# Rotated queries and keys of two heads stacked on 128 partitions, with rewritten engine orders, in a distance-kernel attention block

### Which function is being tuned?

```python
def attention(x, Wq, Wk, Wv, Wo, ...):            # x: 8 x 512 x 256, H = 16 heads, DH = 64, complex
    q, k, v = (cproj(W) for W in (Wq, Wk, Wv))    # z = x @ W, real and imaginary halves
    phase = complex(cos(t * om), sin(t * om))     # om = concat(omega, -omega), by token t
    qr, kr = q * phase, k * phase
    E = exp(clip(-mu * |t_i - t_j|, -30, 0))
    s = real(einsum('bihd,bjhd->bhij', qr, conj(kr)))
    V = sigma_sq / (2 mu) * (1 - E*E) + eta_sq + gamma_sq
    maha = max(|q_i|^2 + E*E * |k_j|^2 - 2 * E * s, 0) / V
    logits = coef * log1p(maha / nu) - 0.5 * DH * log(V)      # causal
    out = softmax(logits) @ v                     # complex v
    return concat(out.real, out.imag) @ Wo
x = x + layernorm(attention(layernorm(x)))
x = x + layernorm(ffn(layernorm(x)))              # silu(gate) * up, hidden 768
```

### What does the change do?

- **Stacking.** `qk` is laid out by part: one tile holds the real parts of both heads (head 0 on partitions 0 to 63, head 1 on 64 to 127), another the imaginary parts. `rotated` is four instructions of 128 partitions a group. A head's scores are two 64-row products that add up in PSUM, on the rows where the head lies. `scores(g, n)` makes tile n of both heads at once, into `ps[0]` and `ps[1]`: four products, real parts first.
- **Orders.** The loop is replaced by lists for groups 1 to 6 and by written-out lists for group 0 and group 7. k is projected, rotated and normed ahead of q; the k projection of group g+2 starts in step g. Tiles go n by n with both heads. ScalarE does all eight `log` of a group and then all eight `exp`. `low_qk` moves from VectorE to GpSimd. `ek` has four buffers, not two.
- **Values.** `values(g)` is made in step g ahead of the first `attend(g)`, which now stands at the end of step g. `values(1)` is made in the opening.
- **Loads.** q, k weights and v weights are loaded apart (`load_weights`, `load_v`) and SP's list is written out. The feed-forward weights are issued by GpSimd behind its last `decay_norm` of group 7.
- **Opening.** The small vector work on the heads' parameters is reordered, the first projections start with the high halves, most `keep_busy` products there are gone, and the stored rotary tables are computed at three different places of ScalarE's list (k = 2 before the first `log`, k = 3 directly ahead of it, k = 4 after the last `exp` of group 0).

```diff
             def load_weights(g):
-                sp.dma_start(w_raw[:, g % 2, :, :], wqkv_d[g]).then_inc(w_in[g % 2], 16)
+                if g >= 2:
+                    sp.wait_ge(wqk_lo, 2 * g - 2)
+                sp.dma_start(w_raw[:, g % 2, QK, :], wqkv_d[g][:, QK, :]).then_inc(w_in[g % 2], 16)
+
+            def load_v(g):
+                if g >= 2:
+                    sp.wait_ge(wv_lo, g - 1)
+                sp.dma_start(w_raw[:, g % 2, V, :], wqkv_d[g][:, V, :]).then_inc(v_in[g % 2], 16)
 
             def load_decay(g):
+                sp.wait_ge(f_dve, counts(g - 1)[8])
...
+            load_v(1)
             load_weights(1)
...
+            load_rope(2)
+            load_rope(3)
+            load_v(3)
+            load_decay(2)
+            load_weights(4)
+            load_wo(0)
+            load_wo(1)
+            store_rope(1)
+            load_v(4)
+            load_decay(3)
+            load_rope(4)
+            load_weights(5)
+            load_rope(5)
+            load_wo(2)
+            load_decay(4)
...
+            def rotated(g, z, part):
+
+                pool.wait_ge(mul_dve, counts(g)[8] + 4 * z + 3 + part)
+                if z == K and part == 0 and g >= 2:
+                    pool.wait_ge(s_rdy, counts(g)[8] - 8)
+                pool.tensor_tensor(qk[:, g % 2, 2 * z + part, :], rm[:, (RC, RS)[part], :], rm[:, (IS, IC)[part], :],
+                                   ALU.add if part else ALU.subtract).then_inc(rot_pool, 1)
+
...
+            def load_ffn():
+                for w, w_d in ((wgt, wg_d), (wut, wu_d), (wdt, wd_d)):
+                    pool.dma_start(w, w_d).then_inc(ffn_in, 16)
...
+            for g in range(1, G - 1):
+                decay_norm(g, 1, 0)
+                if g >= 2:
+                    low_v(g)
+                decay_norm(g, 1, 1)
+                decay_norm(g, 2, 0)
+                sum_squares(g + 1, K)
+                rotated(g + 1, K, 0)
+                decay_norm(g, 2, 1)
+                decay_norm(g, 3, 0)
+                low_qk(g + 1, Q)
+                decay_norm(g, 3, 1)
+                if g < 6:
+                    low_qk(g + 2, K)
+                rotated(g + 1, K, 1)
+                sum_squares(g + 1, Q)
+                rotated(g + 1, Q, 0)
+                rotated(g + 1, Q, 1)
+                decay_norm(g + 1, 0, 0)
+                decay_norm(g + 1, 0, 1)
+            low_v(7)
...
+            load_ffn()
...
+            def scores(g, n):
+                c, w = counts(g), width(n)
+                if n == 0:
+                    pe.wait_ge(rot_pool, c[4] + 4)
+                if n == 0 and g == 0:
+                    pe.wait_ge(rot_dve, 2)
+                    pe.wait_ge(sq_act, c[4] + 4)
+                pe.wait_ge(x_dve, c[8] + HH * n)
+                for part in range(2):
+                    for hh in range(HH):
+                        row = slice(hh * DH, (hh + 1) * DH)
+                        last = mm(ps[hh][:, 0:w], qk[row, g % 2, 2 * Q + part, TILES[n] * P:(TILES[n] + 1) * P],
+                                  qk[row, g % 2, 2 * K + part, 0:w], start=(part == 0), stop=(part == 1))
+                        if part:
+                            last.then_inc(s_rdy, 1)
...
-                mm(ps[n % 2][:, 0:w], qk[:, g % 2, hh, TILES[n] * P:(TILES[n] + 1) * P], qk[:, g % 2, HH + hh, 0:w],
-                   start=True, stop=True).then_inc(s_rdy, 1)
...
+            for g in range(1, G - 1):
+                scores(g, 1)
+                turn(g - 1, 0, 3)
+                if g >= 2:
+                    out_project(g - 2, 1, 0)
+                norms_k(g + 1)
+                attend(g - 1, 0, 2)
+                turn(g - 1, 1, 0)
+                scores(g, 2)
+                project(g + 1, Q, 0)
+                attend(g - 1, 0, 3)
+                project(g + 1, Q, 1)
+                turn(g - 1, 1, 1)
+                scores(g, 3)
+                if g >= 2:
+                    out_project(g - 2, 1, 1)
+                turn(g - 1, 1, 2)
+                attend(g - 1, 1, 0)
+                norm_q(g + 1)
+                turn(g - 1, 1, 3)
+                attend(g - 1, 1, 1)
+                out_project(g - 1, 0, 0)
+                if g >= 2:
+                    values(g, 0, turned=counts(g - 1)[8] + 7)
+                if g < 6:
+                    project(g + 2, K, 0)
+                attend(g - 1, 1, 2)
+                scores(g + 1, 0)
+                if g >= 2:
+                    values(g, 1, turned=counts(g - 1)[8] + 8)
+                attend(g - 1, 1, 3)
+                turn(g, 0, 0, behind=g)
+                out_project(g - 1, 0, 1)
+                if g < 6:
+                    project(g + 2, K, 1)
+                turn(g, 0, 1, behind=g)
+                attend(g, 0, 0)
+                turn(g, 0, 2)
+                attend(g, 0, 1)
...
+            act.preload_act_table_set("natural_log")
+            keep_values(0, 1)
+            keep_norm_k(0, 0)
+            high_qk(2)
+            keep_norm_k(0, 1)
+            rope_sines(3)
+            square(1, K, 0)
+            log(0, 0, 0)
+            square(1, K, 1)
+            exp(0, 0, 0)
+            log(0, 1, 0)
...
+            for g in range(1, G - 1):
+                log(g, 0, 0)
+                keep_turned(g - 1, 0, 3)
+                keep_norm_k(g + 1, 0)
+                log(g, 1, 0)
+                log(g, 0, 1)
+                keep_norm_k(g + 1, 1)
+                log(g, 1, 1)
+                square(g + 1, Q, 0)
+                log(g, 0, 2)
+                keep_turned(g - 1, 1, 0)
+                keep_y(g - 1, 0)
+                square(g + 1, Q, 1)
+                log(g, 1, 2)
+                keep_turned(g - 1, 1, 1)
+                log(g, 0, 3)
+                log(g, 1, 3)
+                keep_turned(g - 1, 1, 2)
+                exp(g, 0, 0)
+                exp(g, 0, 1)
+                keep_turned(g - 1, 1, 3)
+                if g < 6:
+                    square(g + 2, K, 0)
+                if g >= 2:
+                    keep_values(g, 0)
+                high_v(g + 1)
+                if g < 5:
+                    high_qk(g + 3)
+                exp(g, 0, 2)
+                exp(g, 0, 3)
+                if g >= 2:
+                    keep_values(g, 1)
+                keep_y(g - 1, 1)
+                keep_turned(g, 0, 0)
+                exp(g, 1, 0)
+                keep_turned(g, 0, 1)
+                if g < 6:
+                    square(g + 2, K, 1)
+                exp(g, 1, 1)
+                exp(g, 1, 2)
+                keep_turned(g, 0, 2)
...
+            for g in range(1, G - 1):
+                distance(g, 0, 0)
+                decay(g, 0, 1)
+                distance(g, 0, 1)
+                rotate(g + 1, K, IS)
+                if g >= 2:
+                    add_output(g - 2, 0, 1)
+                rotate(g + 1, K, IC)
+                decay(g, 1, 0)
+                distance(g, 1, 0)
+                decay(g, 1, 1)
+                distance(g, 1, 1)
+                if g >= 2:
+                    add_output(g - 2, 1, 0)
+                logits(g, 0, 0)
+                decay(g, 2, 0)
+                decay(g, 2, 1)
+                distance(g, 2, 0)
+                distance(g, 2, 1)
+                inverse(g - 1, 1)
+                rotate(g + 1, Q, RC)
+                logits(g, 0, 1)
+                rotate(g + 1, Q, RS)
+                decay(g, 3, 0)
+                distance(g, 3, 0)
+                decay(g, 3, 1)
+                rotate(g + 1, Q, IS)
+                logits(g, 0, 2)
+                distance(g, 3, 1)
+                if g >= 2:
+                    add_output(g - 2, 1, 1)
+                logits(g, 0, 3)
+                bounds(g + 1)
+                rotate(g + 1, Q, IC)
+                logits(g, 1, 0)
+                add_output(g - 1, 0, 0)
+                logits(g, 1, 1)
+                if g < 6:
+                    rotate(g + 2, K, RC)
+                logits(g, 1, 2)
+                inverse(g, 0)
+                if g < 6:
+                    rotate(g + 2, K, RS)
+                decay(g + 1, 0, 0)
+                logits(g, 1, 3)
+            distance(7, 0, 0)
+            decay(7, 0, 1)
+            add_output(5, 0, 1)
+            distance(7, 0, 1)
```

More of the change, by code:

```diff
@@ L48 @@
 OWN = 2
+K, Q = 0, 1
 ROPES = H // 4
@@ L646, in norm_q, with first_norm_q @@
                 last.then_inc(nq_rdy, 1)
-            def values(c, g, half):
-                pe.wait_ge(pt_act, c[8] - 1 + half)
+            def first_norm_q():
+                pe.wait_ge(sq_act, counts(0)[4] + 4)
+                for i in range(NT):
+                    for a in range(2):
+                        last = mm(py[:, i * HH:(i + 1) * HH], sq[:, Q, a, i * P:(i + 1) * P], heads[:, :, 0],
+                                  start=(a == 0), stop=(a == 1))
+                last.then_inc(nq_rdy, 1)
@@ L650, in values @@
+            def values(g, half, turned=None):
                 if half == 0:
```

(57 more changed lines are left out.)

1100 lines of the change are left out of this document (498 added, 602 removed).

### Where does the old version spend its time?

The page is one execution under the profiler, slowest core; times in us unless marked ns, Lnnn a source line. Parts: engine busy times, 40 slices in busy tenths (PEclk is TensorE's granted clock), DMA queues, the critical chain, the costliest instruction groups (busy, mean ns, idle before and its releaser), DMA issues.

```text
span 298.4 us, 4862 instructions; the slowest of 8 cores (289.6 to 298.4 us)
## 1 busy us (share of the span) xinstructions
PE 260.1 (87%) x1426; PEld 202.5 (68%) x1426; DVE 238.4 (80%) x554; ACT 220.2 (74%) x451; POOL 206.7 (69%) x198
## 2 busy tenths in 40 slices
PE   5659948368999999999999859999999899999990
PEld 2238523156788889688788736897888678866980
DVE  3697999398899899799989793998999795186445
ACT  4564156699989969997998674789989989606641
POOL 3973996258998899898885994888898750012561
PEclk9957985959999999999999975999999999999997
DMA  5389697246751295188049911700600100000002
GB/s 145 90 165 148 81 75 167 99 133 187 231 182 44 58 249 199 62 192 234 0 88 245 352 57 29 287 3 0 228 21 0 37 1 2 0 0 3 0 2 71
DMA packets 13610, 31.12 MB, mean 104 GB/s; under 512 B 1184, under 2 KB 2448, under 8 KB 13584
## 3 DMA queue, kind: packets, MB, share of 16 engines
q1 hardware_dynamic: 12816, 28.44, 38.3%
q0 software_dynamic: 432, 2.36, 2.2%
q10 hardware_dynamic: 336, 0.01, 0.1%
HBM read 27.01 MB, written 3.79 MB: 103 GB/s over the span
## 4 chain that ended last, share of the span: by engine, by line
PE 38%; DVE 26%; ACT 15%; issue 10%; POOL 8%; DMA 2%; DVEq 0%; SPq 0%; ACTq 0%; POOLq 0%
PE ps L669 6%; PE po L704 5%; DVE rm L1201 4%; PE py L692 4%; PE pa L626 4%; PE pp L681 3%; DVE lg L1352 3%; POOL ek L486 3%; POOL qk L477 3%; DVE ps L1337 3%; DVE lg L1346 2%; ACT lg L1009 2%; ACT pr L1017 2%; DMA w_raw<-wqkv 2%; PE pp L657 2%
## 5 line engine op out<-in xcount | busy, mean ns | idle before, releaser
L477 POOL TENSOR_TENSOR qk<-rm 64x512 f32<-64x512 f32 x56 | 76.1, 1359 | 16.7 <-DVE rm L1201 13.1
L486 POOL TENSOR_TENSOR ek<-tabs,kn 128x512 f32<-128x512 f32 (+1 forms) x64 | 64.1, 1012 | 13.6 <-DVE lg L1346 7.3
L1352 DVE CUSTOM_DVE_ANT_0 lg<-lg,tabs,nco 128x512 f32<-128x512 f32 (+1 forms) x64 | 52.4, 830 | 5.7 <-ACT lg L1009 5.6
L669 PE MATMUL ps<-qk 128*128 128x512 f32 (+3 forms) x128 | 49.1, 476 | 5.8 <-DVE lg L1346 5.8
L626 PE MATMUL pa<-xt,wt 128*128 128x512 f32 x168 | 47.1, 422 | 7.3 <-DVE rm L1201 7.3
L1009 ACT ACTIVATE lg<-lg,qb 128x512 f32<-128x512 f32 (+1 forms) x64 | 34.2, 559 | 13.8 <-DVE lg L1346 13.6
L626 PEld LDWEIGHTS pa<-xt,wt 128*128 128x128 f32 x168 | 31.1, 194 | 14.8 <-issue 8.4
L1337 DVE TENSOR_TENSOR ps<-ps,tabs 128x512 f32<-128x512 f32 (+1 forms) x64 | 31.3, 489 | 12.0 <-PE ps L669 11.8
L692 PEld LDWEIGHTS py<-pt,vt 128*128 128x128 f32 x280 | 35.7, 192 | 4.6 <-issue 3.3
L1201 DVE TENSOR_TENSOR rm<-pa,tabs 128x512 f32<-128x512 f32 x56 | 36.4, 677 | 2.2 <-POOL qk L477 1.1
L1017 ACT ACTIVATE pr<-lg,nmax 128x512 f32<-128x512 f32 (+1 forms) x64 | 35.4, 556 | 2.7 <-DVE nmax L1352 2.5
(11 more groups left out here) (202 smaller groups left out, 448.0 us busy)
## 6 DMA issues: line engine op xcount, KB each, us to landing
tabs<-vec_d SPq DMA_DIRECT2D x6, 1536.0 KB, 10.9
w_raw<-wqkv SPq DMA_DIRECT2D x7, 768.0 KB, 10.7
tabs<-rope_d SPq DMA_DIRECT2D x6, 512.0 KB, 5.9
tabs<-vec_d SPq DMA_DIRECT2D x4, 512.0 KB, 13.2
wot<-wo SPq DMA_DIRECT2D x8, 256.0 KB, 5.2
rope_d<-rope_w SPq DMA_DIRECT2D x7, 256.0 KB
tabs<-vec_d SPq DMA_DIRECT2D x4, 256.0 KB, 11.8
w_raw<-wqkv SPq DMA_DIRECT2D x3, 256.0 KB, 6.3
```

Source lines behind the costliest of these rows:

```text
L477: pool.tensor_tensor(qk[part * DH:(part + 1) * DH, g % 2, z * HH + hh, :], rm[row, 2 * part, :], rm[row, 2 * part + 1, :], ALU.add if part ...
L486: pool.tensor_tensor(ek[:, n % 2, 0:w], tab(par, hh, E2_T, w), kn[:, hh, 0:w], ALU.mult).then_inc(ek_pool, 1)
L669: mm(ps[n % 2][:, 0:w], qk[:, g % 2, hh, TILES[n] * P:(TILES[n] + 1) * P], qk[:, g % 2, HH + hh, 0:w], start=True, stop=True).then_inc(s_r ...
L1352: dve.tensor_tensor_reduce(lg[:, hh, at(n)], lg[:, hh, at(n)], tab(g % 2, hh, T3_T, w), head_nco(g, hh, 0), 3e38, ALU.add, ALU.min, nmax[: ...
```

### How long did it take before?

| | us |
|---|---|
| median of 3 runs | 299.37 (297.45 to 300.62) |
| the profiled execution | 300.63 |
| its span on the slowest core | 298.4 |
| spans of the eight cores | 289.6 to 298.4 |
| busy: TensorE, VectorE, ScalarE, GpSimd | 260.1, 238.4, 220.2, 206.7 |

### Did it help?

The edit saved 6.6% of the run time.

The changed kernel takes 279.6 us where the kernel before takes 299.4: the ratio is 0.934, with a 95% interval of 0.926 to 0.943. A later set of six runs of the same kernel gave 279.0 (278.6 to 279.9).

A forecast was written before the change was run, and what follows sets the result against it. PE was taken to bound an undisturbed step, busy for all 24.94 us. The sum 300.6 + 8.1 - 8.6 - 7.2 + 1 - 8.7 = 285.2 us for the profiled execution became a median of 284, range 276 to 297.

The forecast's parts named there:

- the good end: Whole kernel: everything lands favourably, with batches at 0.2, opening -12 and tail -2, giving 277 us; chance 0.14.
- Switches: Score products: each 64-row batch costs 0.3 us extra, 27 batches from group 1's first Ln, +8.1 us (5.4 to 9.5).
- Opening: Up to group 1's first Ln: reordered DVE and ACT work brings it to 68.3 us, -8.6 us (-4 to -13).
- Work done earlier: Opening: PE already does projections, values, first transposes and attention products that lay behind group 1's first Ln, -7.2 us.
- Group 1: Step of group 1: too light for PE to bound it, so DVE sets its length, +1 us.
- Feed-forward weights: Their three POOL loads leave group 4 for POOL's last place, removing a delay there, -8.7 us (-3 to -9).
- Tail: End of the kernel: the same work in another order, 0, within 2 us either way.
- The ring: Steps: query rotation and norms over two shared PSUM projection banks become the bound, a step 28.4 us, time 298; chance 0.13.
- the rival: Score batches of four: the row halves do not overlap, +3.1 us over seven steps, time 306; chance 0.08.
- The opening didn't keep its length: Denies the rival for the opening: DVE's added angle pairs leave only 4 of 15.8 us gain, time 296; chance 0.10.

The follow-up runs named there:

- Experiment 1: Changed kernel with one 128-row score product a head and tile instead of two 64-row ones; no time ratio, spans 265.8 to 267.9 us against 274.8 to 277.9.
- Experiment 6: Changed kernel with the third stored rotary table made ahead of the first Ln again, not after group 0's last Exp; 284.5 us, ratio to before 0.950.
- Experiment 5: Kernel before with only the three feed-forward weight loads moved behind the last group's work in POOL's list; 292.3 us, ratio to before 0.975.
- Experiment 4: Changed kernel with the three feed-forward weight loads issued by POOL in group 4 again; 279.5 us, ratio to before 0.935.
- experiment 3: Changed kernel with all four products of a score batch on rows 0 to 63, so halves never overlap; 313.8 us, ratio to before 1.051.

### Why the prediction came out as it did

The forecast was 284 us within 276 to 297, faster; the time is 279.6. The direction held, and so did the mechanisms of the largest terms; every rival but the good end is out. Four sizes were off, and two mechanisms with them: what bounds the step of group 1, and what the feed-forward loads hang on. The span of core 4 fell by 20.5 us against the core read before (277.9 for 298.4), where the sum had 15.4:

- **Switches, mis-sized: +8.1 forecast, some +10.7 by the rows after.** The step failed in "I take 0.3", and the bounds of 0.20 to 0.35 were themselves too low. The entry, 0.20, was right. The exit was taken as at most 0.15, from the transposes behind the key norms; behind projections and attention products it is 0.20. Four batches add 1.58 us, and 24.9 + 1.58 is the 26.48 of the trace; 27 batches at that rate make 10.7. Experiment 1 confirms it from the other side, with about 10 us.
- **Opening, right: -8.6 forecast, -8.8 measured** (68.12 for 76.95). The first decay at 36.46 and the first Ln at 40.80 had been put at 36 and 41.7. Experiment 6 shows that the place of the third table is worth some 5 us of it, more than half of them by the clock that PE keeps.
- **Work done earlier, -7.2: consistent.** Behind the first Ln of group 1 the value projections number 144 instead of 168 records and the attention products 266 instead of 280. It has no run of its own.
- **Group 1, +1 forecast, none came.** "DVE sets it" failed: PE idles for 0.25 us in the whole of 176. The step was judged as if DVE had the load of a full one.
- **Feed-forward weights, -8.7 forecast: right in size, wrong in what it hangs on.** Experiment 5 gives 7.1 us in the old kernel. Experiment 4 shows that the new place isn't what the changed kernel needs.
- **Tail, 0 forecast, about -2.4 measured.** PE's 2.36 us of idle in the earlier trace rows are gone (47.12 busy in 47.12). The sentence "the same work in another order" overlooked that the other order could fill gaps that the rows showed, 35.01 us with 32.65 busy.
- **What is left.** The steps before were 25.2 to 25.4 us long at their middle, not 24.94; four of them give about -1.4. Idle of PE outside tail and stall gives -0.4. Some -2.3 us I can't assign to one place.

These give 10.7 - 7.2 - 8.7 - 2.4 - 0.4 - 1.4 - 2.3 = -11.7, the 187.72 to 175.98 us between the first Ln of group 1 and the feed-forward part; with the opening's -8.8 it is the -20.5. The switches' miss of 2.6 us hides part of the other misses, 7.7 the other way; by that much the forecast's nearness is luck.

*Rivals.* The ring never bound: PE waits for no rotation in any steady step. The halves overlap in batches of four (1.92 us, where 2.8 or more would have shown otherwise), and experiment 3 prices their not doing so at 34 us, to 313.8; the rival had 306. The opening didn't keep its length. The good end had 277 with batches at 0.2 (its own terms, 8.1 less than 284, give 276); the time is nearer to it than to 284, but with batches at 0.4 and a gain elsewhere, so that its number came close is luck.

The loads of the others were near: DVE 21.25 (21.2 forecast), ACT 19.7 (20.5), POOL 19.6 (19.8) a step.

### What carries over to other kernels?

When two small-row products replace one full one, price the overlap and the visits apart: the overlap here was complete and worth 34 us, each visit cost 0.40, and both hang on having the small-row products side by side. When PE has no idle left, a cheaper batch is worth only what the next input allows; look at once for the wait that it runs into. A delay that leaves PE idle in the opening can cost more than itself: 1.8 us became some 5 in experiment 6 by the clock that fell. A stall that two parts of a change would each remove must be counted once, and only undoing each part alone shows which one is needed; and idle that the rows show in a stretch that is reordered is a possible gain, to be bounded like any other cost.

### What did the runs show of the hardware?

- Visits to 64-row products cost 0.20 us inside, at every length from 128 to 512 columns (0.65, 1.06, 1.49, 1.92) and with one half or two (3.63 for 3.44), and 0.15 to 0.20 in the next 128-row work. Two score batches behind each other pay the first once (1.51 for 1.29), and so do scores and key norms when nothing holds up the norms' weights (2.35 for 2.15).
- Two halves work independently in a batch whatever the order in which their products are written (1.92 us both ways).
- An addition of 64 partitions costs POOL what one of 128 does: 1359 ns before, 1436 ns now for 512 columns.
- In the opening of experiment 6 PE idled for 3.60 us ahead of a batch where the changed kernel has 1.54, and the batch ran at the lower clock level: 2.93 us for 1.56.
